# A recommendation tower on one core: the pace signals moved by one gather, and the last tile handled in one piece

**Trace summary.** How to read it: one execution, slowest core, us unless ns; L and a number is a source line. 1 busy time by engine, 2 the same in 40 slices (tenths; PEclk the granted TensorE clock), 3 DMA queues, 4 the chain that set the end, 5 groups by cost and what they waited for, 6 DMA issues and landing times.

```text
span 111.2 us, 2790 instructions
## 1 busy us (share of the span) xinstructions
PE 101.1 (91%) x1095; PEld 85.3 (77%) x1095; DVE 66.8 (60%) x157; ACT 76.7 (69%) x175; POOL 70.7 (64%) x80
## 2 busy tenths in 40 slices
PE   4968999999999999999969989979969999799891
PEld 4626756878768888799869977969858999499780
DVE  2398999999999994225952984120696204900601
ACT  5399679999989969996998892219994214720650
POOL 3777777777777777777767777777767777000000
DMA  2999989999422121122122221122211222000000
GB/s 46 367 383 399 389 285 198 153 328 337 120 72 52 43 55 47 47 60 62 49 52 49 69 55 47 47 55 69 53 47 47 58 65 52 24 0 6 0 6 1
DMA packets 6497, 11.93 MB, mean 107 GB/s; under 512 B 2694, under 2 KB 3462, under 8 KB 6484
## 3 DMA queue, kind: packets, MB, share of 16 engines
q1 hardware_dynamic: 4163, 7.01, 20.9%
q0 software_dynamic: 2304, 4.72, 16.1%
q10 hardware_dynamic: 16, 0.02, 0.1%
HBM read 11.74 MB, written 0.00 MB: 106 GB/s over the span
## 4 chain that ended last, share of the span: by engine, by line
POOL 49%; issue 21%; PE 19%; ACT 3%; DMA 3%; DVE 2%; POOLq 1%; DVEq 0%
POOL rows L343 48%; PE hid L567 8%; PE gram L558 7%; DMA rows<-tbl,idx 3%; ACT zt L351 3%; DVE zt L260 2%; PE tp L577 2%; PE tp L542 1%; PE hid L583 1%; ACT xt L351 1%; POOLq L337 0%; DVE h L483 0%; POOL ident L323 0%; POOL ident L321 0%; POOLq L342 0%
## 5 line engine op out<-in xcount | busy, mean ns | idle before, releaser
L343 POOL DMA_INDIRECT rows<-tbl,idx x72 | 69.8, 970 | 22.9 <-issue 21.7
L530 PE MATMUL hid<-hot,part 128*128 128x512 f32 x128 | 34.9, 428 | 1.3 <-DVE hot L455 1.3
L530 PEld LDWEIGHTS hid<-hot,part 128*128 128x128 f32 x128 | 25.5, 205 | 8.0 <-ACT part L351 1.4
L455 DVE TENSOR_TENSOR hot<-gram,row_no 128x1536 fp32r<-128x1536 f32 x16 | 28.0, 1750 | 2.8 <-PE gram L514 2.2
L351 ACT ACTIVATE zt<-gram 5x96 f32<-5x96 f32 (+8 forms) x80 | 18.3, 229 | 10.0 <-PE gram L558 9.0
L558 PE MATMUL gram<-xt 128*64 128x52 f32 (+1 forms) x640 | 19.9, 223 | 1.3 <-ACT zt L351 1.0
L567 PE MATMUL hid<-zt,w_sb 128*128 128x128 f32 x160 | 19.9, 278 | 1.1 <-DVE zt L260 0.6
L558 PEld LDWEIGHTS gram<-xt 128*64 128x64 f32 x640 | 19.2, 138 | 2.3 <-ACT zt L351 1.3
L567 PEld LDWEIGHTS hid<-zt,w_sb 128*128 128x128 f32 x160 | 18.7, 192 | 2.1 <-ACT zt L351 1.9
L252 DVE COPY zt<-gram 14x96 f32<-14x96 f32 (+3 forms) x32 | 8.2, 257 | 14.5 <-PE gram L558 14.1
L414 ACT ACTIVATE h<-hid,b_sb 128x128 f32<-128x128 f32 x16 | 5.8, 367 | 12.1 <-PE hid L567 11.9
(11 more groups left out here) (35 smaller groups left out, 48.9 us busy)
## 6 DMA issues: line engine op xcount, KB each, us to landing
tbl<-picked_tables SPq DMA_DIRECT2D x8, 512.0 KB, 8.4
w_sb<-w SPq DMA_DIRECT2D x5, 256.0 KB
rows<-tbl,idx POOLq DMA_INDIRECT x72, 2.6
w_sb<-w SPq DMA_DIRECT2D x1, 512.0 KB, 16.3
found<-x_p SPq DMA_DIRECT2D x1, 256.0 KB, 6.5
zt<-dot SPq DMA_DIRECT2D x16, 0.1 KB
w_sb<-w SPq DMA_DIRECT2D x1, 128.0 KB, 10.7
b_sb<-b SPq DMA_DIRECT2D x1, 128.0 KB, 12.5
```

What stands on the lines that cost most here:

```text
L343: pool.indirect_dma_start(rows[:, t % 2, row_of(p), :], None, tables[f][:, :], bass.IndirectOffsetOnAxis(ap=idx[:, t, f:f + 1], axis=0),). ...
L455: dve.tensor_tensor(hot[:, k % 2, c:c + ROWS_ONCE, :], dve_ids(k).rearrange("p (o n) -> p o n", o=1).to_broadcast([P, ROWS_ONCE, B]), row_ ...
L530: last = pe.matmul(lookup_bank(k), part[:, i, n, c, :], hot[:, i, c, :], start=n == 0 and c == 0, stop=n == 1 and c == ROWS_EACH - 1)
```

**Starting point.**

| what | us |
|---|---|
| time, median of 3 runs (lowest to highest) | 113.76 (113.51 to 113.99) |
| the profiled execution's own time | 112.97 |
| its span in the trace | 111.2 |
| busy in the span: TensorE matmul / weight load | 101.1 / 85.3 |
| busy: VectorE / ScalarE / GpSimd | 66.8 / 76.7 / 70.7 |
| GpSimd's share of the chain that ended last | 49% |

**Computes.**

```python
e = jnp.stack([tbl_f[ids[:, f]] for f in range(26)], axis=1)   # (512, 26, 128)
combined = jnp.concatenate([e, r_dense_x[:, None, :]], axis=1)
z = jnp.einsum('bfd,bgd->bfg', combined, combined)[:, triu_i, triu_j]
h = jnp.concatenate([z, r_dense_x], axis=1)                    # 479 features
h = jnp.maximum(h @ W_top1 + b_top1, 0.0)                      # 512
h = jnp.maximum(h @ W_top2 + b_top2, 0.0)                      # 256
y = h @ W_top3
```

**Patch.** The last tile loses its split: one round of products after all five blocks, all z copies after it, and then layer 1 with its five steps. Chunk 2 of its layer 1 is written to a free bank of `tp`, and 18 matmuls on the identity stand between the products and layer 1. `PACE_FROM` goes from 1 to 2. The test on `n` admits negative values: with 1 the signals stand ahead of gathers 1, 3, 5 and so on, with 2 ahead of gathers 0, 2, 4 and so on.

```diff
--- before.py
+++ after.py
@@ -31,7 +31,7 @@
 
 
 TURNS, ROWS_ONCE = 2, BY_DVE // 2
-PACE_FROM, PACE = 1, 2
+PACE_FROM, PACE = 2, 2
 
 
 
@@ -90,9 +90,7 @@
          ("lookup", 3), ("block", 0, 3), ("lookup", 4), ("block", 0, 4), ("lookup", 5), ("block", 1, 0),
          ("lookup", 6), ("block", 1, 1), ("lookup", 7), ("block", 1, 2)]
 BY_ACT_BLOCKS = [(0, k) for k in range(NB)] + [(1, 0), (1, 1)]
-
 LAST = TILES - 1
-EARLY_BLOCKS = 3
 
 
 def row_of(v):
@@ -101,7 +99,7 @@
 
 
 WARM = 4
-WARM_SECOND, WARM_THIRD = 16, 6
+WARM_SECOND, WARM_THIRD, WARM_LAST = 16, 6, 18
 N1, N2 = 512, 256
 C1 = N1 // P
 
@@ -169,7 +167,7 @@
             return hid[:, k % 2, :, :].rearrange("d a b -> d (a b)")
 
         def chunk(t, c):
-            return hid[:, (t + c) % 2, c // 2, :]
+            return tp[:, 1, 0, :] if (t, c) == (LAST, 2) else hid[:, (t + c) % 2, c // 2, :]
 
         s_no = sem("row_no_ready")
         s_zero = sem("ident_zeroed")
@@ -273,16 +271,11 @@
             z_early(copy, t, samples).then_inc(main_done, 1)
             for step in between:
                 step()
-            if t < LAST:
-                z_late(copy, t, samples)
+            z_late(copy, t, samples)
             for step in then:
                 step()
             eng.wait_ge(main_done, t + 1)
             z_lows(copy, t, samples).then_inc(done, 1)
-
-        def z_rest(eng, copy, samples, done):
-            eng.wait_ge(s_gram, TILES + 1)
-            z_late(copy, LAST, samples).then_inc(done, 1)
 
         @block.sync
         def _(sp):
@@ -424,9 +417,9 @@
             z_copies(act, copy, 2, (0, 1), s_main_a, s_za)
             xt_block(act, copy, 3, 1)
             relus(2, range(C1))
-            z_copies(act, copy, LAST, (0, 1), s_main_a, s_za, [partial(xt_block, act, copy, LAST, 3)])
+            xt_block(act, copy, LAST, 3)
             xt_block(act, copy, LAST, 4)
-            z_rest(act, copy, (0, 1), s_za)
+            z_copies(act, copy, LAST, (0, 1), s_main_a, s_za)
             relus(LAST, range(C1))
 
         @block.vector
@@ -499,9 +492,8 @@
             xt_block(dve, dve.tensor_copy, 3, 0)
             pair_product(3)
             xt_block(dve, dve.tensor_copy, 3, 2)
+            results(2)
             z_copies(dve, dve.tensor_copy, LAST, (2, 3), s_main_v, s_zv)
-            results(2)
-            z_rest(dve, dve.tensor_copy, (2, 3), s_zv)
             results(LAST)
 
         @block.tensor
@@ -565,7 +557,7 @@
 
                 for j in steps:
                     last = pe.matmul(chunk(t, c), w1_sb[:, j, P * c:P * (c + 1)], zt[:, j, t, :],
-                                     start=j == 0 and (t < LAST or c < 2), stop=j == STEPS - 1, skip_group_check=True)
+                                     start=j == 0, stop=j == STEPS - 1, skip_group_check=True)
                 if steps[-1] == STEPS - 1:
                     last.then_inc(s_l1, 1)
 
@@ -661,29 +653,23 @@
             transposes(3, 1)
             stay_warm(0, WARM_THIRD)
             ready_for_layer1(2)
-            chunks(2, (0, 1))
+            chunks(2, (0,))
             transposes(3, 2)
-            chunks(2, (2, 3))
-            ready_for_products(LAST, range(EARLY_BLOCKS))
-            products(LAST, range(COUPLES), 1, LATE_COLS).then_inc(s_gram, 1)
+            chunks(2, (1, 2, 3))
             transposes(LAST, 3)
             layer2_all(2)
+            transposes(LAST, 4)
             blocks_in_xt(LAST, (3,))
             bias2(LAST)
+            ready_for_products(LAST, range(NB))
+            products(LAST, range(COUPLES), *whole).then_inc(s_gram, 1)
+            pe.wait_ge(s_y, LAST)
+            stay_warm(0, WARM_LAST)
             ready_for_layer1(LAST)
-            layer1(LAST, 0, range(EARLY))
-            transposes(LAST, 4)
-            pe.wait_ge(s_y, LAST)
-            layer1(LAST, 1, range(EARLY))
-            blocks_in_xt(LAST, (4,))
-            products(LAST, range(COUPLES), *whole).then_inc(s_gram, 1)
-            for c in (2, 3):
-                layer1(LAST, c, range(EARLY))
-            z_done(TILES + 1)
             for c in range(C1):
-                if c >= 2:
-                    pe.wait_ge(s_h1, C1 * LAST + c - 1)
-                layer1(LAST, c, range(EARLY, STEPS))
+                if c == C1 - 1:
+                    pe.wait_ge(s_h1, C1 * LAST + 2)
+                layer1(LAST, c, range(STEPS))
             for j in range(C1):
                 layer2(LAST, j)
```

**Outcome.** Change in run time: +4.7%.

The changed kernel took 118.78 us in the median of four runs (118.13 to 119.75), the kernel before 113.88 (113.51 to 114.32). The ratio is 1.047 (95% interval 1.0425 to 1.0515), so the change makes the kernel slower, by 4.9 us between the medians, which alone give 1.043. The four runs fall in two pairs: 118.13 and 118.18 with TensorE's mean granted clock at 1.00, 119.37 and 119.75 with 0.985 and 0.986. The profiled one took 118.18, its span is 116.3. Ratios leave disturbed runs out, medians count every run.

What follows compares the result with a forecast made beforehand. It took the end to be set by unbroken GpSimd gathers, then a serial tail. Copies 3.2 plus layer 1 2.4 minus a gain of 0.9 made net 4.7 us, so 118.4 us, range 117.5 to 120.0.

Steps and rivals of the forecast that it cites:

- 3.2 and 2.4: Last tile's end: z copies between products and layer 1 cost 3.2 us more, layer 1 behind them 2.4 more.
- Its picture of where the work had been: Last tile before: early products, z and corner copies, three of five layer 1 steps ran while last rows were arriving.
- The gain: Before the last products: TensorE, no longer standing in layer 1, reaches the last transposes sooner, saving 0.9 us.
- the landing time: Last gather: rows there 3.39 us after issue, as in one case, so at 96.83.
- the old end: Kernel before: unbroken gathers to last issue at 93.44, then serial landing, transposes 97.51, copy, products 98.80, late z copies, layers.
- The pace: Gathers and VectorE: signals come one gather earlier; VectorE's phase shifts long gathers by one, 0.6 us either way.
- the range that was given: Whole changed kernel: 117.5 to 120.0 us around a predicted 118.4.
- The clock: TensorE, idle twice ahead of the last products: if its clock fell, they and layer 1 take up to some us more.
- the 18 matmuls on the identity would fit within the copies: Between last products and layer 1: the matmuls on the identity fit within the copies; no added time was given.

**Why the prediction held in sum, and which of its terms were off.**

The main cause is that work which had run while the last gathered rows were on their way, or beside the late copies, now runs behind the last products. In the changed kernel's trace the z copies between the last products and layer 1 take 5.26 us for 2.04 before (+3.22), and from the start of layer 1 behind them to layer 2 it is 4.54 for 2.13 (+2.41). The prediction had 3.2 and 2.4 for these two, from tile 2, which had never been split: the same copies and the same layer 1 stood in the trace of the kernel before, and that is why the terms held. Its picture of where the work had been is a little too simple: of the 24 early instructions of layer 1 only 12 ran ahead of the last products (at 96.74 and 97.95), the other 12 beside the late copies (at 102.67).

Layer 1's part is shown by a run: with layer 1 alone unsplit the kernel took about 1.0 us more (ratio 1.0085; 114.11 us in the runs where the clock stayed up, for 113.38), and its trace has 4.53 for 2.13 there, less a gain of 1.0 ahead of the last products. The copies' part is read from the traces and from a remainder: with the pace moved, layer 1 and the copies unsplit, and the early products kept, the kernel took 118.01 for 113.38, 4.1% more, of which the two parts that were run alone explain 0.8% and 0.85%. The copies alone were not tried.

The gain was put at 0.9 and measured 1.54: from the last gather's issue to the last products it was 5.36 before and 3.82 after. The step that failed is the landing time, taken from one gather that took 3.39; the last rows would then have been there at 96.83, 0.7 ahead of the transposes at 97.51, and no row gives the other 0.2. The page of the kernel before has 2.6 us from issue to landing as the median of its 72 gathers:

```profile
rows<-tbl,idx POOLq DMA_INDIRECT x72, 2.6
```

That would have given 96.04 and a gain of 1.5. The last gather of the changed kernel landed 2.56 after its issue, and three of its block's four transposes had by then been done, at 95.70, so that only one was left. The prediction also told the old end as gathers and then landing, transposes, copy and products. In the trace before, the chain left the gathers at 81.71, and the last transposes stood behind layer 1 and not behind the landing, as the prediction itself said further on. With that work gone from the wait, the last gather's landing is in the chain of the changed kernel.

The pace was mis-sized and misread. The prediction saw that the signals come one gather earlier and not later, but gave the change 0.6 us either way, through the phase of VectorE's turns against the gathers. With the pace alone moved the kernel took 114.23 us for 113.38, and VectorE's turns had hardly moved (the first turns of the first two tables at 4.54 and 9.71 for 4.55 and 9.74). With one more signal ahead of the first gather, that nothing waits for, and the old pace, it took 114.01 for 112.91. So the main cost is the signal between the arrival of the indices and the first gather: in the changed kernel that gather starts at 3.64 for 2.90, 0.08 of it because the indices came later, and since the gathers follow each other with the same 0.30 between them to the end, the delay stays. The last one is 1.04 later. The other 0.30 is gathers that took longer, whose cause no run isolates; with the pace alone moved it was 0.33, and with the one signal more, some gathers were shorter and made up 0.18. Gathers do become longer and shorter from kernel to kernel, as the prediction thought, but that is the smaller part.

These two misses partly cancel: 3.2 + 2.4 - 1.5 + 1.0 is 5.1 in the traces, where the prediction had 4.7. The medians differ by 4.9, and 118.78 lies in the range that was given. That they come so near is luck in part: 118.78 lies between two runs with the clock at 1.00 and two with a lower one.

The clock was named as a risk and came in part. Two of the four runs had a mean clock of 0.985 and 0.986 and took 119.37 and 119.75, the other two 118.13 and 118.18. In a variant with a few matmuls more ahead of the last transposes, a profile caught it: a mean of 0.69 of full speed over the last products, 0.50 at its lowest, and 5.49 us for 3.94. The Trainium skill, in "TensorE: Matmul & The Clock Gate", Part 1, says that the gate knows two states, 2.4 GHz when busy and 1.2 GHz when idle; the trace agrees with its 1.00 and 0.50. The clock isn't the main cause, as the changed kernel's profile, at 1.00 throughout, has the whole 5.1 us. That the 18 matmuls on the identity would fit within the copies held: without them layer 1 started no sooner behind the copies (5.4 us for 5.26), and the kernel took 121.58, with the clock at half at the start of layer 1 in the profile.

What lets the clock fall ahead of the last products stays open. The early products put back into the changed kernel left it at 1.00 in four of four runs, but with layer 1 alone unsplit, where they stand too, it fell in four of eleven. The few matmuls more left the last wait, for the last row and ScalarE's copy, as it was, and it fell in two of six.

**What to carry to other kernels.**

When the last input arrives late, count what can be done before it: here the stretches moved behind the last arrival were paid in full, and an unsplit tile in the same trace gave their price. Take a landing time from all transfers of a kind, not from one: one gather took 3.39, the median of the 72 was 2.6. What stands between the first arrival and the head of a chain that runs without a break, even one signal, moves the whole chain. Where TensorE has to wait some us ahead of its last stretch, matmuls on the identity that end before the wait does can keep its clock up: with 18 of them layer 1 to layer 2 took 4.54 us at a clock of 1.00, without them 6.45 in the profiled run, and the kernel was about 2% slower, not all of it shown to be theirs.

**What the runs showed of the hardware that was not expected.**

A semaphore increment by GpSimd, placed between its wait for the indices and its first gather, put 0.65 us ahead of that gather (first gather at 3.55 for 2.90); the same increment ahead of later gathers shows no such gap, as gathers then follow each other with 0.30 between them, with a signal or without. GpSimd's sequencer passes these later signals well ahead of the gathers: in the kernel before, ten of them by 12.0 us, when eight gathers had started.

And TensorE's clock fell in some runs of one kernel and not in others: in one profile to 0.50, after a stretch in which TensorE was busy for 1.50 of 2.46 us, while in the changed kernel's profile it stayed at 1.00 after one with 1.50 of 2.90.
